# Image attention as one stream of steps, with its result stored tokens by channels

## The diff under test

The image attention becomes one sequence of 32 steps (4 batches by 8 query blocks). In step n TensorE makes the scores of block n, then the weighted values of block n - 3 with tokens on partitions (128 tokens by 256 channels), then one or two projection units of the next batch. The 12 units of batch 1 all run at the end of step 7. The high and low parts are made of unscaled exponentials; the inverse of the row sum is applied to the product. The input is transposed on TensorE beside the product (two 128x128 transposes a step), with the bias added ahead by GpSimd; ScalarE scales the product and VectorE adds the two. The result is stored as tokens by channels, half a batch at a time. The token block loads this straight into `t1`; its transposes and copies go away. `q` and `k` have two buffers, the transposed probabilities four slots of one block, and the projection units use two banks of PSUM from batch 2 on.

```diff
-    x1 = nc.dram_tensor("x1_scratch", (B, C, T), F32).ap()
+    x1 = nc.dram_tensor("x1_scratch", (B, T, C), F32).ap()
...
+        def unit_bank(b, u):
+            return wide[u % 4] if b < 2 else wide[u % 2]
+        def share(b, i):
+            if b + 1 == B or (b == 0 and i < QB - 1):
+                return range(0)
+            return range(UNITS) if b == 0 else range(UNITS * i // QB, UNITS * (i + 1) // QB)
...
             def _(sp):
+                for n in range(STEPS):
+                    q = n % SLOTS
+                    if n >= SLOTS:
+                        sp.wait_ge(av_full, n - SLOTS + 1)
+                    sp.wait_ge(ph_hi_done, n + 1)
+                    sp.dma_start_transpose(pt_hi[q][:, :, :], ph_hi[q][:, :]).then_inc(turned[q], 16)
+                    sp.wait_ge(ph_lo_done, n + 1)
+                    sp.dma_start_transpose(pt_lo[q][:, :, :], ph_lo[q][:, :]).then_inc(turned[q], 16)
+                    for dst, src in fills[n::STEPS]:
+                        sp.dma_start(dst, src).then_inc(filled, 16)
+                    if n >= 2 * HALF and n % HALF == 0:
+                        store(n // HALF - 2)
...
             def _(pe):
-                qkv(0)
-                for b in range(B):
-                    for i in range(QB):
-                        scores(b, i)
-                        if b == 0 and i == 2:
-                            pe.wait_ge(qkv_done, QKV)
-                            norm.average(pe, averages)
-                    if b + 1 < B:
-                        qkv(b + 1)
-                    for g in range(NG):
-                        for c in range(CC):
-                            av(b, g, c)
+                def weighted(n):
+                    b, i, q = n // QB, n % QB, n % SLOTS
...
+                    if n >= 2:
+                        pe.wait_ge(mixed_done, n - 1)
...
+                    for c in range(CC):
+                        pe.transpose(avx[n % 2][:, 1, c * P:(c + 1) * P], xs[:, b, c, i * P:(i + 1) * P], ident[:, :])
+                    pe.wait_ge(turned[q], 32 * (n // SLOTS + 1))
+                    split_product(pe, avx[n % 2][:, 0, :], [(pt_hi[q][:, j, :], pt_lo[q][:, j, :], v_hi[b % 2][:, j, :], v_lo[b % 2][:, j, :])
+                                                            for j in range(QB)]).then_inc(av_full, 1)
+                for n in range(STEPS):
+                    b, i = n // QB, n % QB
+                    scores(b, i)
+                    if n >= LAG:
+                        weighted(n - LAG)
...
+                    for u in share(b, i):
+                        if u == 0:
+                            pe.wait_ge(hn_ready, (b + 2) * CC)
+                        unit(b + 1, u)
+                for n in range(STEPS - LAG, STEPS):
+                    weighted(n)
...
             def _(act):
+                def mix(n):
+                    i, g = n % QB, n // HALF
+                    act.wait_ge(av_full, n + 1)
                     act.wait_ge(inv_done, n + 1)
...
+                    act.activation(mixed[g % 2][:, n % HALF, :], avx[n % 2][:, 0, :], ACT.Copy, scale=rowinv[:, i:i + 1]).then_inc(av_scaled, 1)
...
+                for n in range(STEPS):
+                    b, i = n // QB, n % QB
+                    exps(b, i)
+                    if n >= LAG:
+                        mix(n - LAG)
+                    if n == 4:
+                        norm.root(act)
+                    if n == 5:
+                        act.wait_ge(norm.ready, 1)
+                        normalise(1)
+                    if n == 6:
+                        normalise(2)
+                    for u in share(b, i):
+                        high_part(b + 1, u)
+                    if n == QB + 2:
+                        normalise(3)
...
             def _(dve):
+                for n in range(STEPS):
+                    b, i = n // QB, n % QB
+                    row_max(b, i)
+                    if 1 <= n <= LAG:
+                        weights_lo(n - 1)
+                        inverse(n - 1)
+                    if n >= LAG:
+                        weights_lo(n)
+                        inverse(n)
+                        residual(n - LAG)
...
+                    for u in share(b, i):
+                        low_part(b + 1, u)
...
 # token block
                 def load(b, pr):
-                    if not isinstance(b, int) or b or pr > 1:
-                        sp.wait_ge(S["x_full"], b * PAIRS + (pr - 1))
-                    sp.dma_start(xin[pr % 2][:, :, :], x1[b].rearrange("(c p) (n q) -> n p c q", p=P, q=2 * P)[pr]).then_inc(S[f"xin{pr % 2}"], 16)
+                    sp.wait_ge(S["res_done"], b * PAIRS)
+                    sp.dma_start(t1[:, 2 * pr:2 * pr + 2, :], x1.rearrange("b (n t p) d -> b n p t d", p=P, t=2)[b, pr]).then_inc(S[f"x_loaded{pr}"], 16)
...
-                def x_turned(b, pr):
...
-                def x_copy(b, pr):
...
+                first_front()
                 pe.wait_ge(S["consts"], CONSTS)
-                first_front()
```

More of the change, by code:

```diff
@@ L279, with conv_attention @@
 PIECE = 1024
-def conv_attention(nc, xs, x1, scale, shift, norm, fills, w, bias, bias_loaded, fold_bias):
+def conv_attention(nc, xs, x1, scale, shift, norm, fills, w, bias, bias_loaded, fold_bias, ident):
     SCALE = float(C) ** -0.5 / CW_GAIN ** 2
-    QKV, AV = 12, 4
+    UNITS, LAG = 12, 3
     SLOTS = 4
+    STEPS = B * QB
+    HALF = QB // 2
     with ExitStack() as ctx:
@@ L290, in conv_attention @@
         hn_hi, hn_lo = ([s.sb(f"hn_{n}{i}", [P, CC, T], F16) for i in range(2)] for n in ("hi", "lo"))
-        q_hi, q_lo = s.sb("q_hi", [P, CC, T], F16), s.sb("q_lo", [P, CC, T], F16)
-        k_hi, k_lo = s.sb("k_hi", [P, CC, T], F16), s.sb("k_lo", [P, CC, T], F16)
+        q_hi, q_lo, k_hi, k_lo = ([s.sb(f"{n}{i}", [P, CC, T], F16) for i in range(2)] for n in ("q_hi", "q_lo", "k_hi", "k_lo"))
         v_hi, v_lo = ([s.sb(f"v_{n}{i}", [P, QB, C], F16) for i in range(2)] for n in ("hi", "lo"))
@@ L295, in conv_attention @@
         ph_hi, ph_lo = ([s.sb(f"ph_{n}{i}", [P, T], F16) for i in range(SLOTS)] for n in ("hi", "lo"))
-        pt_hi, pt_lo = s.sb("pt_hi", [P, NG, QB, GQ * P], F16), s.sb("pt_lo", [P, NG, QB, GQ * P], F16)
-        mixed = [s.sb(f"mixed{i}", [P, 512]) for i in range(2)]
+        pt_hi, pt_lo = ([s.sb(f"pt_{n}{i}", [P, QB, P], F16) for i in range(SLOTS)] for n in ("hi", "lo"))
+        mixed = [s.sb(f"mixed{i}", [P, HALF, C]) for i in range(2)]
         qk_bias = s.sb("qk_bias", [P, 2, CC])
@@ L318, in _, with store @@
             def _(sp):
-                for b in range(B):
-                    for i in range(QB):
[L321 to L333, removed]
+                def store(g):
+                    sp.wait_ge(mixed_done, HALF * (g + 1))
+                    b, h = g // 2, g % 2
+                    sp.dma_start(x1[b].rearrange("(h t p) d -> h p t d", p=P, t=HALF)[h], mixed[g % 2][:, :, :]).then_inc(stored[g % 2], 16)
+                for n in range(STEPS):
[10 more added lines that the diff above has]
+                        store(n // HALF - 2)
+                store(2 * B - 2)
+                store(2 * B - 1)
+                for half in stored:
+                    sp.wait_ge(half, 16 * B)
                 sp.wait_ge(filled, 16 * len(fills))
@@ new lines, in unit @@
+                def unit(b, u):
+                    name, o, h = units[u]
+                    n = UNITS * b + u
+                    if b < 2:
+                        if n >= 4:
+                            pe.wait_ge(unit_done, n - 3)
+                        if b == 1 and u in (2, 3):
+                            pe.wait_ge(mixed_done, QB - LAG - u % 2)
+                    else:
+                        pe.wait_ge(unit_done, n - 1)
+                    out = unit_bank(b, u)
+                    wh, wl = w[name]
+                    hi, lo = hn_hi[b % 2], hn_lo[b % 2]
+                    if name == "v":
+                        for t in range(2):
+                            toks = slice((2 * o + t) * P, (2 * o + t + 1) * P)
+                            last = split_product(pe, out[:, t * C:(t + 1) * C],
+                                                 [(hi[:, k, toks], lo[:, k, toks], wh[:, k, :], wl[:, k, :]) for k in range(CC)])
+                    else:
+                        cols, toks = slice(o * P, (o + 1) * P), slice(h * 512, (h + 1) * 512)
+                        last = split_product(pe, out, [(wh[:, k, cols], wl[:, k, cols], hi[:, k, toks], lo[:, k, toks]) for k in range(CC)])
+                    last.then_inc(unit_full, 1)
@@ L373, in scores @@
                     qs = slice(i * P, (i + 1) * P)
+                    qh, ql, kh, kl = (part[b % 2] for part in (q_hi, q_lo, k_hi, k_lo))
                     for h in range(2):
                         ks = slice(h * 512, (h + 1) * 512)
-                        last = split_product(pe, score[i % 2][:, ks], [(q_hi[:, k, qs], q_lo[:, k, qs], k_hi[:, k, ks], k_lo[:, k, ks])
```

(195 more changed lines are left out.)

91 lines of the change are left out of this document (23 added, 68 removed).

## What the kernel has to compute

```python
hn = group_norm(x, norm_gamma, norm_beta)
q = conv1x1(hn, wq, bq).reshape(b, c, h * w)
k = conv1x1(hn, wk, bk).reshape(b, c, h * w)
v = conv1x1(hn, wv, bv).reshape(b, c, h * w)
scores = jnp.einsum('bci,bcj->bij', q, k) * c ** -0.5
attn = softmax(scores, axis=2)
out = jnp.einsum('bcj,bij->bci', v, attn)
x = x + conv1x1(out, wp, bp)
t = x.reshape(b, c, h * w).transpose(0, 2, 1)      # b=4, h*w=1024, c=256
t = t + token_block(layer_norm(t))
t = t + experts(layer_norm(t))
```

## Baseline

| | |
|---|---|
| time, median of 3 | 1593.93 us (1593.6 to 1602.22) |
| time of the profiled execution | 1580.31 us |
| its span | 1578.5 us |
| TensorE matmul (PE) busy | 1219.1 us (77%) |
| VectorE (DVE) busy | 773.9 us (49%) |
| ScalarE (ACT) busy | 708.9 us (45%) |
| GpSimd (POOL) busy | 462.5 us (29%) |
| mean granted clock of TensorE | 0.899 |

### One profiled run, no edit

One profiled execution on the slowest core, in us unless ns is written; L12 is line 12 of the kernel. 1 busy time (PEld: TensorE's weight loads), 2 busy tenths in 40 slices (PEclk: granted clock), 3 DMA queues, 4 the chain that ended last, 5 costly groups with the idle time before them and its releaser, 6 DMA issues. The chain is left out here.

```text
span 1578.5 us, 27016 instructions
## 1 busy us (share of the span) xinstructions
PE 1219.1 (77%) x8981; PEld 780.2 (49%) x8982; DVE 773.9 (49%) x1444; ACT 708.9 (45%) x1330; POOL 462.5 (29%) x403
## 2 busy tenths in 40 slices
PE   3888979546398789768977988532499999999992
PEld 1443434223134433333444334431388888888882
DVE  3855463405556564755466544643144444444441
ACT  3554352316566766766775663321133233333321
POOL 0000000010393059107800860177132233322331
PEclk9989999868699989998998999555799999999996
DMA  4486795950642084119403620999433333333326
GB/s 133 120 214 174 188 234 152 281 170 16 117 145 87 15 187 137 39 41 189 147 1 70 170 83 25 243 263 228 77 48 48 52 53 48 49 50 53 51 33 222
DMA packets 347541, 183.49 MB, mean 116 GB/s; under 512 B 271040, under 2 KB 333760, under 8 KB 347328
## 3 DMA queue, kind: packets, MB, share of 16 engines
q1 hardware_dynamic: 313920, 124.66, 34.2%
q0 software_dynamic: 25184, 56.64, 14.6%
q10 hardware_dynamic: 8352, 1.08, 0.5%
HBM read 38.66 MB, written 83.11 MB: 77 GB/s over the span
## 5 line engine op out<-in xcount | busy, mean ns | idle before, releaser
L2077 ACT ACTIVATE moe_hid<-moe_hbank,moe_b1T 128x256 f32<-128x256 f32 x312 | 130.4, 471 | 265.3 <-PE moe_hbank L2034 265.3
L2034 PE MATMUL moe_hbank<-moe_xT,l_w1T 128*128 128x256 f16 x1872 | 212.2, 274 | 42.9 <-DMA moe_xT<-rows_scratch 41.8
L2034 PEld LDWEIGHTS moe_hbank<-moe_xT,l_w1T 128*128 x1872 | 183.7, 98 | 65.2 <-issue 43.4
L2013 POOL DMA_INDIRECT acc_scratch<-moe_y,moe_meta x78 | 122.1, 1565 | 310.7 <-DVE moe_y L2104 288.1
L2049 PE MATMUL moe_ybank<-l_w2T,moe_hid_hi 128*128 x1248 | 206.4, 273 | 0.1
L1109 ACT ACTIVATE block_probs<-block_bank 128x1024 f32<-128x1024 f32 (+1 forms) x192 | 144.8, 809 | 76.6 <-PE block_bank L853 62.8
L2049 PE MATMUL moe_ybank<-l_w2T,moe_hid_lo 128*128 x624 | 170.1, 273 | 0.0
L2089 DVE TENSOR_SCALAR moe_hid_hi<-moe_hid 128x2048 f16<-128x2048 f32 x39 | 47.8, 1227 | 207.0 <-ACT moe_hid L2077 207.0
L2049 PEld LDWEIGHTS moe_ybank<-l_w2T,moe_hid_hi 128*128 128x128 f16 x1248 | 122.1, 98 | 14.6 <-issue 0.4
L850 PE MATMUL block_bank<-block_qkT 128*128 128x512 f16 (+3 forms) x384 | 95.9, 339 | 39.9 <-DMA block_qkT<-block_stack 28.8
L700 POOL COPY block_stack<-block_stack 128x512 f16<-128x512 f16 x16 | 11.2, 700 | 317.6 <-ACT block_stack L1093 317.6
(11 more groups left out here) (330 smaller groups left out, 2490.1 us busy)
## 6 DMA issues: line engine op xcount, KB each, us to landing
rows_scratch<-l_blank SPq DMA_DIRECT2D x32, 1056.0 KB, 5.7
block_raw<-in_L_ffn_w POOLq DMA_DIRECT2D x32, 512.0 KB, 4.6
w_parts<-block_raw_hi POOLq DMA_DIRECT2D x32, 256.0 KB, 4.4
w_parts<-block_raw_lo POOLq DMA_DIRECT2D x32, 256.0 KB, 4.7
l_xs<-in_x SPq DMA_DIRECT2D x8, 512.0 KB, 7.3
x_scratch<-l_xs SPq DMA_DIRECT2D x4, 1024.0 KB, 4.0
block_xin<-x_scratch SPq DMA_DIRECT2D x16, 256.0 KB, 4.4
acc_scratch<-block_res SPq DMA_DIRECT2D x16, 256.0 KB, 2.2
```

Source lines behind the costliest of these rows:

```text
L2013: pool.indirect_dma_start(acc, bass.IndirectOffsetOnAxis(ap=meta[r][:, t, 0:1].bitcast(U32), axis=0), y[r % 2][:, t, :], None, compute_op= ...
L2034: last = pe.matmul(hbank[:, c, :], w1T[:, e, wp, k, c * P:(c + 1) * P], xT[q][:, xp * CC + k, :], start=n == 0, stop=n == 5)
L2077: act.activation(hid[q][:, c, :], hbank[:, c, :], ACT.Gelu, bias=b1T[:, e, c:c + 1], scale=1.0 / (GAIN * GAIN)).then_inc(S["gelu_done"], 1)
```

## Expected

The prediction took TensorE's waits to bound the image attention's gain: 53 us idle, less 16 for transposes, less some 15 remaining, about 22 us saved. With 8 us from the token stage, 30 us gave 1565 us, between 1545 and 1589.

## Measured

New time over old: 0.972, so faster.

The time fell from 1593.76 to 1550.39 us (medians of four), a ratio of 0.972 (0.968 to 0.977). The forecast was 1565 us, between 1545 and 1589. The profiled execution after took 1548.29 us.

A forecast was written before the change was run, and what follows sets the result against it.

The forecast's parts named there:

- TensorE's idle time in the image attention: Image attention, 50 to 332 us: TensorE busy 229 of 282 us, so at most 53 us can be won.
- TensorE waits for the softmax chain: Image attention: TensorE waits for the softmax while scores are made; weighted values and projections put between scores hide it.
- for the last transposes: End of the image attention, 292 to 332 us: nothing covers the last transposes, TensorE idle 14 us, granted clock 0.74.
- the prediction left 15: Image attention: some 15 us of idle time stay, in the first batch and the drain.
- should just keep up: DMA in the image attention: 6.7 us a step, against TensorE's average share of 7.2 us.
- the transposes of the input cost 16 us of TensorE: Image attention: 64 input transposes of about 0.25 us move onto TensorE, 16 us, which the token stage sheds.
- the forecast for the image attention: Image attention: 53 us idle, less 16 us for transposes, less some 15 us still idle: about 22 us saved.
- the token block saves 8 us: Token stage: loses 16 us of transposes and 16 PSUM copies; partly bound by other chains, so 8 us counted.
- The total: Whole kernel: about 22 us from image attention plus 8 us from the token stage, together 30 us saved.
- The strongest way to the other side: Image attention: VectorE and ScalarE need 8.7 us a step, 32 steps take 278 us, 1596 us; slower given 0.07.
- the ring of dependent work: Softmax in each image attention step: four long operations 4.76 us, estimated 6.3 us with small operations, residual and signals.

## Review

### Why the prediction was right in its time, and what it missed

**The main cause.** The changed kernel is faster because TensorE's idle time in the image attention fell from 53 to 17.5 us. The kernel before lost that time mainly to two stalls around the softmax. The new order hides the one nearly whole and the other by half: TensorE's wait for the exponentials fell from 22.0 to 0.4 us and its wait for the transposes from 15.5 to 8.3 us, and the image attention ended 36 us sooner. The stall that it hides by half is DMA: behind each block's two transposes stood a blank fill of 1 MB (a write into a buffer that a later stage uses), on the same queue, so that a block cost the queue 5.6 to 6.3 us while the later blocks of a batch came every 3.7 us. The other is the softmax chain (row maximum, exponential, high part, low part), held to 3.7 us a block by its two buffers of exponentials. In the old order both can be taken away without any new order: with the fills issued behind each batch's last transposes the kernel before took 1571.3 us, with a third buffer of exponentials 1581.2 us, and with both 1539.6 us, where the unchanged kernel beside them took 1587 to 1591 us. The changed kernel takes 1550.4 us (1593.8 us before, beside it). The old order put back into the changed kernel ended the image attention at 327 us with the fills in their place (1571.6 us in all), and at 303 us with the fills moved (1548.4 us); the changed kernel ends it at 296 us.

The queue can be seen in the timeline of SyncE, which issues these transfers, at the end of the image attention before (start, us, line; the inputs of the last transposes had been ready since 297.3 us):

```profile
291.88 0.58 SPq L330 DMA_DIRECT2D rows_scratch<-l_blank  x1
292.56 2.10 SPq L326 DMA_TRANSPOSE conv_pt_hi<-conv_ph_hi  x1
294.71 2.91 SPq L328 DMA_TRANSPOSE conv_pt_lo<-conv_ph_lo  x1
297.66 0.58 SPq L330 DMA_DIRECT2D rows_scratch<-l_blank  x1
298.34 3.34 SPq L326 DMA_TRANSPOSE conv_pt_hi<-conv_ph_hi  x1
301.72 2.17 SPq L328 DMA_TRANSPOSE conv_pt_lo<-conv_ph_lo  x1
303.94 0.58 SPq L330 DMA_DIRECT2D rows_scratch<-l_blank  x1
304.62 2.09 SPq L326 DMA_TRANSPOSE conv_pt_hi<-conv_ph_hi  x1
...
310.25 2.15 SPq L326 DMA_TRANSPOSE conv_pt_hi<-conv_ph_hi  x1
312.44 2.57 SPq L328 DMA_TRANSPOSE conv_pt_lo<-conv_ph_lo  x1
```

The last low part was issued 15 us after it was ready, and TensorE waited 15.5 us for such transposes, in two waits, at a granted clock that fell to 0.74 over the last 40 us. In the new order blocks come every 7.4 us in the middle batches, so the queue keeps up: from 116 to 276 us TensorE is busy all the time. Behind the last scores it does not: SyncE still issues a fill behind each pair there, and TensorE waits 6.2 us for three of the last transposes; what moving the fills would save of that was not run.

**That TensorE's idle time in the image attention bounds the gain there, 53 us at most: right.** The changed kernel leaves 17.5 us of it (the prediction left 15), so that 36 us of it are gone.

**That TensorE waits for the softmax chain and, at the end, for the last transposes, and that work put between the scores hides the chain: right for the changed kernel, but half of the story of the kernel before.** The chain's wait was there (22.0 us) and the new order took it away, yet it was worth little alone: with the third buffer only, the image attention ended at 324.7 us, 4 to 7 us sooner than in two traces of the kernel before (332.1 and 328.5), as ScalarE then waited 15.6 us for transposes to land, and TensorE 19.1. The prediction had DMA only as a rate that "should just keep up" (6.7 us a step). In the middle batches of the new order it did, but the prediction never asked whether it kept up in the old one, nor what stood ahead of the last transposes.

**That the transposes of the input cost 16 us of TensorE: mis-sized, and the main reason why the forecast for the image attention was 22 us where it won 36.** The price was read where 16 of them took 3.9 us, a stretch (332 to 354 us) whose granted clock was 0.53, near the lower level of 1.2 GHz, behind a stretch in which TensorE mostly waited. In the changed kernel a pair of them takes 0.22 us at a granted clock of 1.00, from its start to that of the next matmul:

```profile
246.53 0.38 PE L410 MATMUL conv_avx<-all_ident,l_xs 128*128 128x128 f32 x2
246.75 0.27 PE L272 MATMUL conv_avx<-conv_v_hi,conv_pt_hi 128*128 128x256 f16 x1
```

That makes 7 us for 32 pairs by estimate (the 12.3 us of busy time in the row of the transposes overlap those of their neighbours). And most of these 7 us came back: TensorE's busy time over the image attention went only from 229 to 230.5 us. From 292 to 332 us its last products had run at a granted clock of 0.74: 96 matmuls took 26.1 us, where at the full clock of 2.4 GHz, 0.216 us apart, they take 20.7 us. The prediction had read that clock and gave nothing for getting it back.

**That the token block saves 8 us: 5 measured** (652.4 us from the end of the image attention to its last addition, 647.5 after; in five traces each, 652 to 656 with the old layout and 646 to 648 with the new one). That transposes and copies alone bring it was argued and not tested apart.

**The total, some 30 us forecast and 43 measured: inside the range, partly by luck.** The two profiled executions lie 32 us apart, near the forecast, but by errors that cancel: 36 us in the image attention where 22 were forecast, 5 in the token block where 8 were, and 8 us lost in the routing stretch between token block and experts, which the prediction did not have. In ten traces that stretch took 141 to 153 us, without regard to the order of the image attention: 142.3 us with the new layout, the old order and the fills moved, 150.8 us in the kernel before with the fills moved and a third buffer. Four of five traces with the new layout took 149 to 153 us and four of five with the old one 141 to 144, so the layout may have a part in it; why it varies was not found. The medians lie 43 us apart, and no trace shows where their further 11 us lie: both profiled executions of the kernel before (1580.3 and 1582.9 us) were faster than its median.

**The strongest way to the other side, VectorE and ScalarE needing 8.7 us for each step: did not happen.** In the middle batches, with projections, a step took 7.4 us on average with TensorE full; in the last batch, without them, 5.5 us with TensorE full, where the prediction's estimate for the ring of dependent work was 6.3 us. The 1596 us that it gave for this way do not come out of its own terms: 278 us in place of 282 make 1590 us, and less with the token block's saving.

**What stays open.** What the order is worth on its own: with the new layout the old order ends the image attention at 302.7 us with the fills moved, and the new order at 296.2 us with the fills in their place; with the old layout, the fills moved and a third buffer the old order ends it at 290.3 us. The new order with the fills moved was not run, nor the new order with a third buffer. Spreading the projections is worth about 10 us in the new order: with each batch's projections in one lump it took 1561.4 us and ended the image attention at 306.6 us. Whether a fill delays the transposes only by standing ahead of them on their queue, or would as much from another queue by taking DMA bandwidth, was not tested.

### What to carry to other kernels

Before an order of work is blamed for idle time, look at what stands between two dependent transfers on their queue: here a bulk transfer that nobody waited for delayed those that TensorE and ScalarE waited for, and the new order left it there and gave TensorE other work meanwhile. Take away one stall and look for the wait that replaces it; here a third buffer gave 6 us alone (not clear of the noise), moved fills 20 us, and both together 52 us. And read the price of an instruction from a stretch at the clock at which it will run.

### What the runs showed of the hardware

A transpose took longer to land when a fill stood ahead of it on its queue: in the kernel before, medians of 6.0 and 4.5 us (high and low part) with a 1 MB fill behind each pair (DMA issues from 49 to 332 us, us to landing),

```profile
conv_pt_hi<-conv_ph_hi SPq DMA_TRANSPOSE x32, 6.0
conv_pt_lo<-conv_ph_lo SPq DMA_TRANSPOSE x32, 4.5
```

and 2.7 and 2.8 us in the same kernel with the fills moved:

```profile
conv_pt_hi<-conv_ph_hi SPq DMA_TRANSPOSE x32, 2.7
conv_pt_lo<-conv_ph_lo SPq DMA_TRANSPOSE x32, 2.8
```

The Trainium skill, "DMA: Bandwidth & Descriptors", section "Queues, rings and completion order", says that on each DMA engine descriptors are consumed in ring order. The trace of the kernel before agrees: the fill issued at 309.57 us took 5.6 us to land, until 315.2 us, and the high part's transpose issued behind it at 310.25 us took 5.9, until 316.2 us, about 1 us after the fill. The issue too is held back: SyncE spent a median of 2.13 us on issuing the transpose of a high part before, and 1.23 us with the fills moved. So in these two traces a queue that is behind shows in the length of SyncE's own issues too.
